# Sums of the last convolution layer's lower halves on TensorE and ScalarE, and waits by rows in the block behind it

### What is the reference?

```python
def _L2_conv_ref(x, ...):                  # x: (16, 56, 56, 96)
    ...                                    # conv_w is made from x itself
    xd = jnp.einsum('bhwc,dc->bhwd', x, Wd) + bd
    xp = quick_gelu(xd.transpose(0, 3, 1, 2))
    xc = jax.vmap(conv1)(xp, conv_w)       # 3x3, 32 -> 32 channels, filters of each image
    xd2 = quick_gelu(xc.transpose(0, 2, 3, 1))
    xu = jnp.einsum('bhwd,cd->bhwc', xd2, Wu) + bu
    return xu + x

def _L3_conv_ref(x, ...):
    shortcut = x
    xn = _layernorm(x, norm1_g, norm1_b)
    xs = jnp.roll(xn, (-ss, -ss), axis=(1, 2))
    ...                                    # windows of 49 tokens, attention, projection
    x = shortcut + out
    h = jax.nn.gelu(_layernorm(x, norm2_g, norm2_b) @ fc1_w + fc1_b, approximate=False)
    return x + (h @ fc2_w + fc2_b)
```

### What was edited?

TensorE no longer only makes the way up of the two lower halves: for each of their eight units it accumulates a second matmul, the identity times the image's rows, into the same bank, and ScalarE writes bank plus bias back into the image. VectorE's eight adds of these halves go. All eight units stand in the last block's steps: four at k = -3 behind the first tokens, one at k = -2, three at k = -1. GpSimd's first cuts wait for the count of units added that they read, and TensorE's and GpSimd's later waits go by the count of sums taken. The warming matmuls at k = -2 and -1 go in the last block, and its matmul of ones moves from k = -1 to k = -2.

```diff
--- before.py
+++ after.py
@@ -572,10 +572,10 @@
         def step(k):
             placed, earlier, prev, here, after, further, ahead = (
                 0 <= k + n < QUADS for n in (-3, -2, -1, 0, 1, 2, 3))
-            if k < 0 and (k > -3 or not from_image):
+            if k < 0 and not from_image:
                 keep_warm(2, banks[1])
             if k == -1:
-                before.wait_for_all(pe)
+                before.wait_for_sums(pe, 1)
             if placed and to_image and k <= QUADS:
                 take_y(k - 3)
             if after:
@@ -587,12 +587,20 @@
                 take_y(k - 3)
             if here:
                 attend(k, 0)
+            if k == -1:
+                before.wait_for_sums(pe, 2)
             if after:
                 query(k + 1)
             if ahead and from_image:
                 take_x(k + 3)
             if k == -3:
-                before.finish_up(pe)
+                for i in range(GROUP):
+                    before.up_and_image(pe, i)
+            if k == -2 and from_image:
+                before.wait_for_sums(pe, 3)
+                pe.matmul(o_bank[:, :], ones[:, 0:P], ones[:, :], start=True, stop=True)
+            if k == -1:
+                before.up_and_image(pe, GROUP + 1)
             if here:
                 attend(k, 1)
                 attend(k, 2)
@@ -600,15 +608,15 @@
                     weigh(k, s)
             if prev:
                 xn2_transposed(k - 1)
+            if k == -1 and not from_image:
+                weights.order_rel(pe, banks[4])
+                weights.fold_beta2(pe, banks[6])
             if k == -1:
-                if from_image:
-
-                    pe.matmul(o_bank[:, :], ones[:, 0:P], ones[:, :], start=True, stop=True)
-                else:
-                    weights.order_rel(pe, banks[4])
-                    weights.fold_beta2(pe, banks[6])
+                before.wait_for_sums(pe, GROUP)
             if after:
                 score(k + 1)
+            if k == -1:
+                before.up_and_image(pe, GROUP + 2)
             if prev:
                 hidden(k - 1, 0)
             if here:
@@ -617,6 +625,10 @@
                 hidden(k - 1, 1)
             if further:
                 xn1_transposed(k + 2)
+            if k == -2:
+                before.up_and_image(pe, GROUP)
+            if k == -1:
+                before.up_and_image(pe, GROUP + 3)
             if prev:
                 hidden(k - 1, 2)
             if here:
@@ -698,8 +710,14 @@
 
         def step(k):
             prev, here, after, further = (0 <= k + n < QUADS for n in (-1, 0, 1, 2))
+            if k == -3:
+                for i in range(GROUP):
+                    before.take_sum(act, i)
             if after:
                 query_copy(k + 1)
+            if k == -1:
+                before.take_sum(act, GROUP + 1)
+                before.take_sum(act, GROUP + 2)
             if prev:
                 xn2_t_copy(k - 1)
                 gelu(k - 1, 0)
@@ -709,6 +727,10 @@
                 gelu(k - 1, 1)
             if further:
                 xn1_t_copy(k + 2)
+            if k == -2:
+                before.take_sum(act, GROUP)
+            if k == -1:
+                before.take_sum(act, GROUP + 3)
             if prev:
                 gelu(k - 1, 2)
             if after:
@@ -782,7 +804,8 @@
             if ahead and from_image:
                 if k == -3:
                     pool.wait_ge(pads_done, 4)
-                    before.wait_for_top(pool)
+                if k < 1:
+                    before.wait_for_units(pool, min(k + 5, GROUP))
                 if k == 1:
                     pool.wait_ge(halo_done, 2 * IMAGES)
                 cut_x(k + 3)
@@ -797,7 +820,7 @@
                 later.clear(pool)
             if k == 0 and from_image:
 
-                before.wait_for_all(pool)
+                before.wait_for_sums(pool, HALVES * GROUP)
                 for i in range(IMAGES):
                     fill_halo(pool, image, i, halo_done)
             if k in (3, 4):
@@ -944,8 +967,6 @@
                     find_max(k, s)
             if norms_at(k) and (k > -2 or from_image):
                 norm_stats(k)
-            if k == -2:
-                before.finish_adds(dve)
             if from_image and k + 2 in range(EARLY):
                 normalise1(k + 2)
             if placed and to_image:
@@ -1161,20 +1182,15 @@
 class ConvTail:
 
 
-    def __init__(self, up, add_up, up_added, final):
-        self.up, self.add_up, self.up_added, self.final = up, add_up, up_added, final
-
-    def finish_up(self, pe):
-        self.up(pe, LAYERS - 1, *self.final)
-
-    def finish_adds(self, dve):
-        self.add_up(dve, LAYERS - 1, *self.final)
-
-    def wait_for_top(self, pool):
-        pool.wait_ge(self.up_added, ADDS * (LAYERS - 1) + IMAGES * GROUP)
-
-    def wait_for_all(self, eng):
-        eng.wait_ge(self.up_added, ADDS * LAYERS)
+    def __init__(self, up_and_image, take_sum, up_added, sum_taken):
+        self.up_and_image, self.take_sum = up_and_image, take_sum
+        self.up_added, self.sum_taken = up_added, sum_taken
+
+    def wait_for_units(self, pool, units):
+        pool.wait_ge(self.up_added, ADDS * (LAYERS - 1) + GROUP + units)
+
+    def wait_for_sums(self, eng, sums):
+        eng.wait_ge(self.sum_taken, sums)
 
 
 class Nothing:
@@ -1207,16 +1223,16 @@
     def fold_on_dve(self, dve, banks):
         pass
 
-    def finish_up(self, pe):
+    def up_and_image(self, pe, i):
         pass
 
-    def finish_adds(self, dve):
+    def take_sum(self, act, i):
         pass
 
-    def wait_for_top(self, pool):
+    def wait_for_units(self, pool, units):
         pass
 
-    def wait_for_all(self, eng):
+    def wait_for_sums(self, eng, sums):
         pass
 
 
@@ -1276,6 +1292,7 @@
     hyper_copied = [sem(f"hyper_copied{i}") for i in range(HALVES)]
     hyper_turned, w_conv_done = sem("hyper_turned"), sem("w_conv_done")
     conv_done, mid_done, up_done, up_added = sem("conv_done"), sem("mid_done"), sem("up_done"), sem("up_added")
+    sum_in, sum_taken = sem("sum_in"), sem("sum_taken")
 
     def half_of(n, b, h):
         return (n * IMAGES + b) * HALVES + h
@@ -1306,6 +1323,31 @@
             rows = image[0:C, b, first:first + UNIT_ROWS, 0:SIDE]
             dve.scalar_tensor_tensor(rows, unit_ps[c][0:C, 0:UNIT].rearrange("c (r x) -> c r x", r=UNIT_ROWS),
                                      b_up[:, n:n + 1], rows, ALU.add, ALU.add).then_inc(up_added, 1)
+
+    def unit_of_sum(i):
+        b, g = order(LAYERS - 1)[HALVES + i // GROUP]
+        first = UNIT_ROWS * (GROUP * g + i % GROUP)
+        return b, g, image[0:C, b, first:first + UNIT_ROWS, 0:SIDE]
+
+    def bank_of_sum(i):
+        return unit_ps[i] if i < GROUP else conv_ps[1]
+
+    def up_and_image(pe, i):
+        b, g, rows = unit_of_sum(i)
+        n, c = LAYERS - 1, i % GROUP
+        pe.wait_ge(mid_done, use_of(n, b, g) + 1)
+        if i < GROUP:
+            pe.wait_ge(up_added, GROUP * (use_of(n, b, g) - 1) + c + 1)
+        elif i > GROUP:
+            pe.wait_ge(sum_taken, i)
+        pe.matmul(bank_of_sum(i)[0:C, 0:UNIT], w_up[group(c), n, :], mid[group(c), b, g, :], start=True, stop=False)
+        pe.matmul(bank_of_sum(i)[0:C, 0:UNIT], ident[0:C, 0:C], rows, start=False, stop=True).then_inc(sum_in, 1)
+
+    def take_sum(act, i):
+        b, g, rows = unit_of_sum(i)
+        act.wait_ge(sum_in, i + 1)
+        act.activation(rows, bank_of_sum(i)[0:C, 0:UNIT].rearrange("c (r x) -> c r x", r=UNIT_ROWS),
+                       ACT.Identity, bias=b_up[:, LAYERS - 1:LAYERS]).then_inc(sum_taken, 1)
 
     def turns(j):
         return range(TURNS_OF_BANK * j, min(TURNS_OF_BANK * (j + 1), TURNS))
@@ -1455,8 +1497,8 @@
             convolve(n, *third)
             up(pe, n, *second)
             convolve(n, *fourth)
-            up(pe, n, *third)
             if n + 1 < LAYERS:
+                up(pe, n, *third)
                 features(n + 1, 0, 0)
                 features(n + 1, 0, 1)
                 up(pe, n, *fourth)
@@ -1600,12 +1642,10 @@
             statistics(n)
             pool_pixels(n)
             weights_of(n)
-            for b, g in order(n)[:-1]:
+            for b, g in order(n)[:-HALVES] if n == LAYERS - 1 else order(n):
                 add_up(dve, n, b, g)
-            if n + 1 < LAYERS:
-                add_up(dve, n, *order(n)[-1])
-
-    return ConvTail(up, add_up, up_added, order(LAYERS - 1)[-1])
+
+    return ConvTail(up_and_image, take_sum, up_added, sum_taken)
 
 
 SWINS = {0: SwinShape(8, 4), 3: SwinShape(7, 3)}
```

### What did one profiled run look like?

How to read it: one execution, slowest core, us unless ns; L and a number is a source line. 1 busy time by engine, 2 the same in 40 slices (tenths; PEclk the granted TensorE clock), 3 DMA queues, 4 the chain that set the end, 5 groups by cost and what they waited for, 6 DMA issues and landing times.

```text
span 499.3 us, 15680 instructions; the slowest of 8 cores (492.0 to 499.3 us)
## 1 busy us (share of the span) xinstructions
PE 462.6 (93%) x6459; PEld 325.5 (65%) x6459; DVE 355.0 (71%) x1253; ACT 311.7 (62%) x534; POOL 286.5 (57%) x413
## 2 busy tenths in 40 slices
PE   6789999999979998888988888999999999999995
PEld 4466677776657775634343456777777777777783
DVE  6878777788847885512543869888888888888761
ACT  1468777778755777162252045777777777778761
POOL 5558598666526542054085238877777777766431
PEclk9999999999997999997999779999999999999998
DMA  6415600000000000034061000000000000000000
GB/s 133 128 14 135 121 5 3 3 2 1 3 1 3 3 3 0 2 86 118 1 154 51 0 3 3 13 14 15 15 14 13 15 15 14 13 15 15 15 13 24
DMA packets 15322, 14.93 MB, mean 30 GB/s; under 512 B 10160, under 2 KB 14036, under 8 KB 14932
## 3 DMA queue, kind: packets, MB, share of 16 engines
q1 hardware_dynamic: 11884, 11.08, 8.9%
q0 software_dynamic: 1536, 2.50, 2.0%
q10 hardware_dynamic: 1832, 0.37, 0.5%
HBM read 6.38 MB, written 2.41 MB: 18 GB/s over the span
## 4 chain that ended last, share of the span: by engine, by line
PE 83%; DVE 9%; POOL 3%; issue 2%; ACT 2%; DMA 1%; ACTq 0%; POOLq 0%; DVEq 0%
PE bank L558 14%; PE bank L568 11%; PE bank L420 9%; PE bank L505 7%; PE bank L515 7%; PE bank L492 5%; PE bank L480 5%; PE bank L463 4%; PE bank L470 4%; PE bank L534 4%; PE bank L1433 4%; PE bank L1338 1%; PE bank L635 1%; PE bank L1298 1%; DVE image L1307 1%
## 5 line engine op out<-in xcount | busy, mean ns | idle before, releaser
L743 POOL TENSOR_TENSOR first_prob<-first_prob,first_row_max 128x512 f32<-128x512 f32 (+1 forms) x39 | 38.6, 993 | 43.6 <-DVE first_row_max L895 43.4
L743 POOL TENSOR_TENSOR last_prob<-last_prob,last_row_max 128x392 f32<-128x392 f32 x48 | 40.6, 849 | 28.7 <-DVE last_row_max L895 28.7
L735 POOL TENSOR_TENSOR last_rstd<-last_moments,minus_half 98x8 f32<-98x8 f32 (+1 forms) x19 | 27.7, 1457 | 39.1 <-DVE last_moments L841 39.1
L558 PE MATMUL bank<-last_xn_t,last_w 128*128 128x392 f32 x96 | 42.5, 534 | 1.2 <-ACT last_xn_t L646 1.2
L1536 POOL DMA_DIRECT2D conv_down<-conv_front x48 | 23.7, 503 | 33.7 <-ACT conv_front L1488 33.5
L735 POOL TENSOR_TENSOR first_rstd<-first_moments,minus_half 128x8 f32<-128x8 f32 (+2 forms) x17 | 22.2, 1308 | 34.2 <-DVE first_moments L841 34.2
L766 POOL TENSOR_SCALAR last_xn<-last_x_all,last_moments,last_rstd 98x96 f32<-98x96 f32 x56 | 39.8, 718 | 1.5
L558 PE MATMUL bank<-first_xn_t,first_w 128*128 128x512 f32 (+1 forms) x78 | 38.6, 586 | 1.3 <-ACT first_xn_t L646 1.3
L568 PE MATMUL bank<-last_w,last_hid_t 128*98 128x96 f32 x384 | 36.9, 253 | 0.0
L646 ACT ACTIVATE last_prob_t<-bank 128x392 f32<-128x392 f32 x48 | 23.1, 505 | 21.1 <-PE bank L505 20.9
L568 PEld LDWEIGHTS bank<-last_w,last_hid_t 128*98 128x98 f32 x384 | 34.6, 167 | 2.0 <-issue 0.5
(11 more groups left out here) (219 smaller groups left out, 1204.6 us busy)
## 6 DMA issues: line engine op xcount, KB each, us to landing
conv_down<-conv_front SPq DMA_DIRECT2D x48, 50.8 KB, 2.4
conv_down<-conv_front POOLq DMA_DIRECT2D x48, 50.8 KB, 2.1
conv_w_hyper<-L_Wh SPq DMA_DIRECT2D x2, 1188.0 KB, 11.9
y<-last_y SPq DMA_DIRECT2D x16, 147.0 KB
first_x_all<-x SPq DMA_DIRECT2D x1, 1392.0 KB, 8.6
first_x_all<-x SPq DMA_DIRECT2D x1, 768.0 KB, 7.2
first_w<-L_w ACTq DMA_DIRECT2D x2, 144.0 KB
last_w<-L_w SPq DMA_DIRECT2D x2, 144.0 KB
```

Source lines behind the costliest of these rows:

```text
L558: pe.matmul(by_token(h_bank[i], n), w1[:, i * P:(i + 1) * P], xn2_t[:, 0:n, :, :], start=True, stop=True).then_inc(h_done, 1)
L735: last = pool.tensor_tensor(rstd[:, norms, 0:n], moments[:, 5, norms, 0:n], minus_half[0:TOKENS, norms, 0:n], ALU.pow)
L743: pool.tensor_tensor(logits, logits, row_max[:, s, 0:2 * n].unsqueeze(2).to_broadcast([P, 2 * n, N]), ALU.subtract).then_inc(sub_done, 1)
```

### How fast was the old version?

| | us |
|---|---|
| median of 3 runs | 499.57 |
| lowest and highest | 498.61, 501.84 |
| the profiled execution's time | 501.41 |
| its span on the slowest core (core 1) | 499.3 |
| spans of the other cores | 492.0 to 498.8 |
| TensorE matmul busy | 462.6 (93%) |
| VectorE busy | 355.0 (71%) |
| ScalarE busy | 311.7 (62%) |
| GpSimd busy | 286.5 (57%) |
| mean granted TensorE clock, core 1 | 0.969 |

### Faster or slower?

Slower: a run takes 0.84% more time than it did.

The changed kernel takes 503.55 us (median of 7 runs) against 498.61 us (7 runs of the kernel before beside it). The ratio is 1.0084, 95% interval 1.0051 to 1.0116: 0.8% slower. By that interval the loss is 2.5 to 5.8 us. Each set holds one execution far above the rest (556.16 and 576.85 us), which the ratio leaves out.

The account below looks back on a forecast made before the run. TensorE's list up to the second key was taken as the bound: of 3.3 us gained on VectorE, 1.9 remain on TensorE, taken as 1 us for the kernel. Forecast 498.5 us, between 495.5 and 502.

Parts of the forecast that it names:

- VectorE freed, first normalisation 3.3 us earlier: Last block's start: without VectorE's adds, first tokens are taken about 1 us earlier, normalisation at about 281.5, 3.3 us earlier.
- A unit costs 1.3 us: TensorE, last block: a full-clock matmul in a row estimated at 0.65 us, so 1.3 us per unit, 10.4 for eight.
- Eight units, so the second key at 294.7 us instead of 296.61: TensorE's list at full clock, eight units among the last block's first links: second key starts at 294.7 us, not 296.61.
- The sum ended at the second key: TensorE's timeline was added up only to the second key: of 3.3 us on VectorE, 1.9 remain on TensorE.
- The slow clock: Cores whose clock comes back sooner lost less to half clock before, so less gain remains; 1 us taken for the kernel.
- The other side: Half clock falls on TensorE's new units, each takes 2.6 us; second key near 299.5 us, 3 us late: 502.5 us.

### Why was the prediction wrong?

**The main cause.** The change puts eight pairs of float32 matmuls into TensorE's list, one pair after another, between the first tokens and the first exponentials of the last block. A pair takes 1.65 us where another follows, and the eight took 12.8 us; before, four ways up in a row took 0.91 us. Every link of the start (transpose, key, query, scores, exponential) then stands behind some of the pairs. With the eight image matmuls left out, which also brings the first four ways up together, the stretch from the last convolution to the first transpose of probabilities fell from 22.6 to 16.5 us on the two cores that kept their full clock. With all pairs kept, but in the first four the ways up put in a row ahead of the image matmuls, it fell to 19.6 or 19.7 us on five cores and to 20.1 or 20.2 on three, and the kernel went from 0.8% slower to 0.4% faster than the one before.

**Step by step.**

- *VectorE freed, first normalisation 3.3 us earlier (at about 281.5 us).* Right: it started at 281.18 us instead of 284.88, and the first tokens at 277.22 instead of 278.67; about 0.4 us of both lay ahead of the stretch, whose first mark was 276.8 us on this core (7) and 277.2 on core 1 before. But TensorE was not ready for it: with four units still in its list its first transpose came at 285.42 us, 3.0 us after the normalisation ended at 282.37.

- *A unit costs 1.3 us.* This is the term that was mis-sized. It was worked out as two times 0.65 us, half of a full matmul's 1.34 us at half clock. In the trace each matmul of a pair starts 0.83 us after the one ahead of it. Put in a row, four ways up from different groups of 32 rows took 0.85 us together until the next began, and four image matmuls with the same weights 2.7 us, 0.68 each: 3.6 us for four units instead of 6.5. The estimate fits the image matmuls in a row and neither kind in alternation. With the image matmuls left out, a single way up between wider matmuls took 0.83 us as well. The weight loads show the difference: in the changed kernel each pair of loads begins together with its own matmul (278.51 us, in the rows below and in the timeline of TensorE), not under the one ahead of it.

```profile
277.68 0.24 PEld L1343 LDWEIGHTS bank<-conv_mid,conv_w_up 32*96 32x96 f32 x2
278.51 0.24 PEld L1344 LDWEIGHTS bank<-image,ident 96*96 96x96 f32 x2 [0.58 <-issue]
283.88 0.13 PEld L435 LDWEIGHTS bank<-ident,last_x_t 96*98 96x98 f32 x1 [0.17 <-issue]
```

  The Trainium skill, in "TensorE: Matmul & The Clock Gate", section "The mechanism" of its part on packing small matmuls, says that matmuls in different row groups run at the same time, and that a weight load overlaps with running matmuls only when its row group differs. The trace agrees for the ways up in a row (0.85 us for four, against 0.83 for a single one between image matmuls) and for the loads of the first three groups, whose 32 rows lie within the 96 of the identity. Two things in the trace do not fit the second rule, and there the measurement decides. The fourth group, rows 96 to 127, was no faster in its pair (starts at 282.64 and 283.47 us). And the load for the next tokens' transpose, on the same 96 rows as the image matmul ahead of it, began at 283.88 us under that matmul, 0.33 us ahead of its own matmul at 284.21. Nor is the bank the reason: the step from an image matmul to the next unit's way up, in another bank, took 0.83 us too. What keeps the loads in the pairs from going ahead, no run here shows.

- *Eight units, so the second key at 294.7 us instead of 296.61.* It came at 296.71 us, 2.0 us after the forecast. The eight units took 12.8 us instead of 10.4, and TensorE waited 0.43 us for ScalarE between two units in the same bank: 2.9 us, more than the 1.9 us that were to remain. The first unit began 0.5 us earlier than forecast and the rest was 0.3 us shorter, which gave part of it back.

- *The sum ended at the second key.* The link behind it, the first exponential, was put at nothing. It stood in ScalarE's list behind the last sum, and its table load of 1.28 us behind that again: 7.0 us from the first scores to the first exponential instead of the 3.3 of the kernel before, and TensorE waited 1.06 us. With the exponential put ahead of the last sum the stretch lost 1.1 us and the wait was gone.

- *The slow clock.* The forecast counted from the core on which half clock had cost most. Six of the eight cores took 19.5 to 19.7 us for the stretch before, and only two 21.0 and 20.9; all took 22.6 or 22.7 after. So the loss was 3 us on six cores and 1.7 us on two. The forecast's 1 us of gain for the kernel, less than the 1.9 us of its sum, allowed for that only by a guess. That the clock would stay up was right: it was 1.00 from 276 to 304 us on all eight cores in the profiled execution.

- *The other side: half clock on the new units, 502.5 us.* The time, 503.55 us, came near it, by luck: the clock was full, and the units were long without it. The figure was not worked out either: eight units at 2.6 us instead of 1.3 put the second key at 305.1 us and not at 299.5, which holds only if fewer than four of the eight ran at half clock.

**What was not the cause.** The four warming matmuls: taking them alone from the kernel before cost 0.3% (0.03 to 0.56%), and in the changed kernel the clock stood at 1.00 without them. Early tokens and waits by rows: with these kept and the adds back on VectorE the kernel was within its interval of the one before (ratio 1.0020, 0.9992 to 1.0048), with TensorE at a clock of 0.50 for 4 us or more on every core. With seven warming matmuls in TensorE's gaps besides, it took 496.92 us against 501.12 before, 0.8% faster. How much of that the warming matmuls alone would give the kernel before was not run.

**What stays open.** The stretch explains 2.7 us on the mean of the cores, and the intervals allow 2.5 to 5.8 us. The cores' own spans say a little more: over six executions of the changed kernel their mean was 497.7 us and the longest 501.8, over 28 of the kernel before in a later set 494.8 and 498.3. So the mean core lost 2.9 us, about what the stretch lost, and the longest core 3.5 us. These two sets did not run side by side, and the kernel before moved between sets by as much (498.61, 500.68 and 501.12 us), so the size of the loss beyond the stretch stays open.

### What carries over to other kernels?

Work moved to the engine with the longest list is priced where it stands in that list: ask which links of the chain come behind it, follow the sum through to the first link that all engines share, and do it on a core whose clock fell least. Keep matmuls of one kind together: four ways up in a row (32 rows each, four different groups) and then four additions in a row cost 3.6 us where alternating pairs cost 6.5. Where gaps are made on TensorE, look at the granted clock before calling the gap a gain.

### What did the runs show of the hardware that was not expected?

The half clock weighed nearly as much as the work that the change adds. With the image matmuls gone the same stretch took 16.5 us on cores at 1.00 and up to 20.7 us on cores that fell to 0.50, in one execution: up to 4.2 us, where leaving the image matmuls out gave back 6.1; seven warming matmuls brought the variant with VectorE's adds from 19.8 to 17.8 us on the mean. The Trainium skill, "TensorE: Matmul & The Clock Gate", section "What's actually happening", says that a monitor sets the gate by how busy the engine has been and that activity releases it. The runs agree in part: the list with hardly a gap (changed kernel) was at 1.00 on all cores, the ones with gaps fell on six (image matmuls left out) and on eight (VectorE's adds). But with the image matmuls left out, core 4 stayed at 1.00 while its matmuls were busy for 1.83 of the 4 us from 280 to 284 us. And on core 1 of the kernel before the clock fell at 282 us, after 14 us in which TensorE's longest gap in the trace was 0.15 us; its next gap, of 1.94 us, came only at 284.0 us. Two stretches of that core:

```profile
281.00:282.00 1.00, 1.00 (x5) 0.39 (x4) 0.96 (x5) 0.00 (x0) 0.00 (x0) 1.00 0.00 0
282.00:283.00 1.00, 1.00 (x4) 0.78 (x3) 0.90 (x7) 0.00 (x0) 0.09 (x1) 0.51 0.00 0
```

Which cores fall, and when, differed within one execution of one program, and no run here shows what decides it.
